# A four-layer graph network on one core: its preparation rebuilt around products of row differences

**Profiler page.** One profiled execution on the slowest core, in us unless ns is written; L12 is line 12 of the kernel. 1 busy time (PEld: TensorE's weight loads), 2 busy tenths in 40 slices (PEclk: granted clock), 3 DMA queues, 4 the chain that ended last, 5 costly groups with the idle time before them and its releaser, 6 DMA issues.

```text
span 3695.6 us, 57830 instructions
## 1 busy us (share of the span) xinstructions
PE 2866.6 (78%) x20785; PEld 2044.6 (55%) x20785; DVE 1895.6 (51%) x4781; ACT 956.9 (26%) x2502; POOL 2428.3 (66%) x2376
## 2 busy tenths in 40 slices
PE   1089988699997999999947766667766656888887
PEld 1045544366665888888836555555555543444444
DVE  4456666423333233333327888888888862333323
ACT  1156656423233333333321111111111120000000
POOL 4766655376653666666617777777777735777776
PEclk9999999899998999999975777777778877999999
DMA  5245445476764777777753333333333346666554
GB/s 153 71 175 177 168 166 175 146 231 215 231 198 154 272 268 263 249 260 265 258 161 78 85 84 85 85 85 87 86 83 86 86 136 239 200 203 206 200 193 142
DMA packets 279772, 619.74 MB, mean 168 GB/s; under 512 B 57668, under 2 KB 189852, under 8 KB 272064
## 3 DMA queue, kind: packets, MB, share of 16 engines
q1 hardware_dynamic: 174112, 370.39, 29.1%
q0 software_dynamic: 105376, 245.58, 23.5%
HBM read 474.28 MB, written 141.49 MB: 167 GB/s over the span
## 4 chain that ended last, share of the span: by engine, by line
PE 47%; DMA 13%; DVE 12%; POOL 11%; issue 9%; ACT 6%; SPq 1%; DVEq 1%; POOLq 0%; ACTq 0%
PE banks L1603 27%; DMA arena<-tab_l,ring_of_rows 7%; POOL arena L418 5%; DMA ring_of_rows<-message_pieces,span_sources 5%; PE banks L456 4%; POOL ring_of_rows L1667 4%; PE banks L1623 3%; PE banks L1621 3%; PE banks L368 2%; DVE arena L395 2%; DVE arena L1120 2%; POOL arena L1524 2%; PE banks L431 2%; PE banks L2203 1%; PE banks L1716 1%
## 5 line engine op out<-in xcount | busy, mean ns | idle before, releaser
L1603 PE MATMUL banks<-arena 128*128 128x384 bf16 (+1 forms) x9212 | 1497.1, 312 | 22.1 <-DMA l_pieces<-arena 11.7
L1603 PEld LDWEIGHTS banks<-arena 128*128 128x128 bf16 x9212 | 882.3, 99 | 451.2 <-issue 51.1
L418 POOL DMA_INDIRECT arena<-tab_l,ring_of_rows x831 | 822.0, 989 | 322.3 <-issue 174.9
L368 PE MATMUL banks<-arena 128*128 x1758 | 454.7, 368 | 316.2 <-DVE arena L395 257.6
L1667 POOL DMA_INDIRECT arena<-h_pieces,span_sources x450 | 448.8, 997 | 275.7 <-PE banks L1623 131.4
L1667 POOL DMA_INDIRECT ring_of_rows<-message_pieces,span_sources x450 | 475.7, 1057 | 205.6 <-issue 109.0
L368 PEld LDWEIGHTS banks<-arena 128*128 128x128 f32 x1758 | 339.6, 250 | 419.0 <-issue 416.8
L1667 POOL DMA_INDIRECT ring_of_rows<-x_pieces,span_sources x270 | 300.0, 1111 | 201.1 <-PE banks L1621 133.4
L1667 POOL DMA_INDIRECT ring_of_rows<-l_pieces,span_sources x270 | 268.5, 995 | 187.4 <-PE banks L1621 90.1
L1621 PE MATMUL banks<-ring_of_rows,arena 128*128 128x384 bf16 x990 | 285.9, 337 | 130.1 <-DMA ring_of_rows<-message_pieces,span_sources 127.3
L1120 DVE SCALAR_TENSOR_TENSOR arena<-arena,ring_of_rows 128x128 f32<-128x128 f32 x831 | 283.5, 341 | 123.1 <-DMA arena<-tab_l,ring_of_rows 121.0
(11 more groups left out here) (244 smaller groups left out, 3164.5 us busy)
## 6 DMA issues: line engine op xcount, KB each, us to landing
arena<-edge_counts SPq DMA_DIRECT2D x82, 896.0 KB
arena<-edge_counts SPq DMA_DIRECT2D x82, 672.0 KB, 4.9
edge_counts<-arena SPq DMA_DIRECT2D x34, 1568.0 KB, 5.9
typed_counts<-arena SPq DMA_DIRECT2D x24, 1568.0 KB, 7.0
arena<-scan_mask SPq DMA_DIRECT2D x208, 128.0 KB, 3.2
arena<-typed_counts SPq DMA_DIRECT2D x24, 896.0 KB
arena<-typed_counts SPq DMA_DIRECT2D x24, 672.0 KB, 5.9
arena<-tab_l,ring_of_rows POOLq DMA_INDIRECT x831, 2.6
```

The costliest lines, as they stand in the source:

```text
L368: T.matmul(place(s, k.bank[:n_banks], cols), k.OH[:, s % OH_RING, :], k.RG[:, bass.ds(base, cols)], start=True, stop=True).then_inc(p.prod ...
L418: k.nc.gpsimd.indirect_dma_start(k.RG3[:, i % RING, at:at + width], None, table, bass.IndirectOffsetOnAxis(ap=k.SRC[:, i:i + 1], axis=0)). ...
L1603: t = T.matmul(k.bank[i % N_SUMS][:, 0:rows.shape[-1]], counts[:, s, :], rows, start=s == 0 and n == 0, stop=s == NT - 1 and n == len(term ...
```

**Starting point.**

| | before |
|---|---|
| median of 3 runs | 3703.29 us (3700.46 to 3703.98) |
| the profiled execution's own time | 3699.62 us |
| its span in the profile | 3695.6 us |
| busy: PE, PEld, DVE, ACT, POOL | 78%, 55%, 51%, 26%, 66% |
| granted TensorE clock over the span | 0.891 of full |

**Computes.**

```python
edge_index = jnp.stack([src, dst])
x = _layernorm(x + L0(x, edge_index, ...))            # segment_sum(h[src], dst), then two dense products
x = _layernorm(x + L1(x, edge_index, ...))            # two rounds of segment_sum of normed rows
x = _layernorm(x + L2(x, edge_weight, src, dst, ...)) # segment_max(messages, dst)
x = _layernorm(x + L3(x, edge_index, edge_type_2, ...)) # segment_sum of messages of two types
```

**Patch.** The boundary rows are no longer gathered. The differences between each row of destinations and the row before it go into a table (`STEPUP`), and products of the comparisons with it add up to the boundary row itself in PSUM, with one more column for the row's number. This is done in two halves of 15 sets, inside the preparation, between the steps that make the step tables, and the record gathers are issued there too, before the flag. The feature pieces go from POOL to DVE. Of the four groups of key tables only the first is turned before the first tile's counting; the other nine turns, each with its copy on ACT, stand in the layer's loop, one at every second step. POOL's row stream of the first layer issues the 14 step-row gathers after its first 14 rows. The 14 gathers for the places of the max pass, and what is made of them, move from the preparation into the loop (the two forms of one table become one). Loads are put in another order, and some are only made in the irregular program.

```diff
-WSETS = SETS + SPANS
+WSETS = SPANS + SETS
+HALF_SETS = WSETS // 2
+WINDOW_CHUNKS = ((0, HALF_SETS - SPANS), (HALF_SETS - SPANS, SETS))
+TURNS = [(a, min(a + 4, SETS // 2)) for a in range(0, SETS // 2, 4)]
+TURN_AT = {4 + 2 * n: (1 + n // 3, n % 3) for n in range(3 * (len(TURNS) - 1))}
+PLACES_AT = 30
...
 def prep_tensor(k, a):
+    def window_rows(half):
+        for c in range(SC):
+            T.wait_ge(k.sem("win_compared"), half * SC + c + 1)
+            for s in range(HALF_SETS):
+                if c == 0 and s % 3 == 0:
+                    T.matmul(k.PS[:, s // 3, 0:3 * (P + 1)], k.CMPW[c][:, s * P:(s + 1) * P], k.NOTHING.to_broadcast([P, 3 * (P + 1)]),
+                             start=True, stop=False)
+                t = T.matmul(k.PS[:, s // 3, s % 3 * (P + 1):(s % 3 + 1) * (P + 1)], k.CMPW[c][:, s * P:(s + 1) * P],
+                             k.STEPUP[:, c, :], start=False, stop=c == SC - 1 and s % 3 == 2)
+            t.then_inc(k.sem("win_counted"), 1)
...
 def prep_vector(k, a):
+    def compare(half):
+        for c in range(SC):
+            if half:
+                V.wait_ge(k.sem("win_counted"), c + 1)
+            V.tensor_scalar(k.CMPW[c], k.THR16[:, half * HALF_SETS * P:(half + 1) * HALF_SETS * P], k.FIRSTW[:, c:c + 1],
+                            None, ALU.is_gt).then_inc(k.sem("win_compared"), 1)
+    def starts(half):
+        sets = slice(half * HALF_SETS, (half + 1) * HALF_SETS)
+        rows = k.PS[:, 0:HALF_SETS // 3, 0:3 * (P + 1)].rearrange("p b (s e) -> p b s e", e=P + 1)
+        V.wait_ge(k.sem("win_counted"), SC * (half + 1))
+        V.tensor_tensor(k.LTW..., rows[:, :, :, 0:P], three(k.THR)..., ALU.is_lt).then_inc(o.sem, o.up())
+        V.tensor_reduce(k.WCNT[:, sets], k.LTW..., AX_X, ALU.add).then_inc(o.sem, o.up())
...
+    V.tensor_copy(k.TKI, TK).then_inc(k.prepared("tile_index")[0], 1)
+    compare(0)
     V.wait_ge(k.sem("gather_boundary_rows"), 16)
     V.tensor_copy(k.BROWF, k.BROWS).then_inc(o.sem, o.up())
...
+    V.tensor_copy(k.CE, CEI).then_inc(k.prepared("bounds")[0], 1)
+    compare(1)
+    starts(0)
+    V.wait_ge(*k.prepared("spread"))
...
+    V.tensor_copy(k.ISI, ISF).then_inc(k.prepared("step_tile")[0], 1)
+    V.wait_ge(*k.prepared("step_tile"))
+    starts(1)
...
+    V.tensor_copy(k.FLAG[:], k.bank[5][0:1, 1:2]).then_inc(k.prepared("flag")[0], 1)
...
 def prep_gpsimd(k, a):
-    for c in range(SC):
-        for rows, src in ((k.DCUR, a["dst_rows"]), (k.DNXT, a["next_rows"])):
-            G.indirect_dma_start(...)
+    G.wait_ge(k.sem("win_starts"), 1)
+    for s in range(SPANS):
+        G.indirect_dma_start(k.RECT[:, s, :], None, k.records, ...).then_inc(k.sem("span_rows"), 16)
+    for n, (first, last) in enumerate(WINDOW_CHUNKS):
+        G.wait_ge(k.sem("win_starts"), n + 1)
+        for s in range(first, last):
+            G.indirect_dma_start(k.RECW[n][:, s - first, :], ...).then_inc(k.sem(f"win_rows_{n}"), 16)
...
-def gpsimd_windows(k):
...
-    for n, (a, b) in enumerate(START_CHUNKS):
-        gathers(f"win_rows_{n}", k.BRW, k.dst_table, k.WTKI, a, b)
...
+def vector_piece(k, i):
+    V.tensor_tensor(k.R1[i % 3][:, 0:b - a, :], k.X[:, a:b, :], k.XP0[:, a:b, 0, :], ALU.subtract).then_inc(k.sem("x_rest"), 1)
+def vector_last_piece(k, i):
+    V.tensor_tensor(k.XP0[:, a:b, 2, :], k.R1[i % 3][:, 0:b - a, :], k.XP0[:, a:b, 1, :], ALU.subtract).then_inc(k.sem("x_lo"), 1)
...
 def dense_vector_l0(k, p):
-    vector_windows(k)
+    vector_spans(k)
+    vector_pieces(k, range(0, EARLY_PIECES))
+    vector_keys(k, 0)
+    vector_pieces(k, range(EARLY_PIECES, len(PIECE_CHUNKS)))
     for half in range(ONEHOT_RING):
         one_hots(half)
     vector_rows_hot(k, p, 0)
     vector_rows_hot(k, p, 1)
+    vector_keys(k, 1)
     count_own(0)
     for n, (kind, j, q) in enumerate(p.order):
+        if n == PLACES_AT:
+            places()
+        if n in (PLACES_AT + 3, PLACES_AT + 7):
+            places_out(n > PLACES_AT + 3)
...
 def dense_tensor_l0(k, p):
     for n, (kind, j, q) in enumerate(p.order):
+        if n in TURN_AT:
+            tensor_turn_table(k, *TURN_AT[n], k.bank[4])
+        if n in (PLACES_AT + 2, PLACES_AT + 6):
+            places(n > PLACES_AT + 2)
...
 def gpsimd_rows(k, p, between=None):
             s, at = SPAN * i + t, SPAN * MANY.index(j) + t
+            if s == n and between:        # the 14 gathers of step rows, in the first layer
+                between()
```

More of the change, by code:

```diff
@@ L109 @@
 SPANS = -(-len(MANY) * SPAN // P)
-WSETS = SETS + SPANS
+WSETS = SPANS + SETS
[4 more added lines that the diff above has]
+PLACES_AT = 30
+PREPARED = ("compared", "tile_index", "bounds", "step_tile", "bad", "flag", "slots", "mask", "bases")
+PREPARED_BY_TENSOR = ("counted", "spread", "bad_summed", "slots_turned")
 SLOTS = {"l0": 14, "l1a": 14, "l1b": 14, "l3": 14}
@@ L1359, with tensor_spans @@
 }
-WINDOW_CHUNKS = ((0, 16), (16, SETS))
-START_CHUNKS = (*WINDOW_CHUNKS, (SETS, WSETS))
 PIECE_CHUNKS = [(t, min(t + 4, NT)) for t in range(0, NT, 4)]
-def tensor_windows(k):
+EARLY_PIECES = 7
+def tensor_spans(k):
     T = k.nc.tensor
-    for c in range(SC):
[L1373 to L1391, removed]
     T.wait_ge(k.sem("span_ready"), 1)
@@ new lines, in tensor_turn_table @@
+def tensor_turn_table(k, n, which, bank):
+    T, (first, last) = k.nc.tensor, TURNS[n]
+    terms = (((k.WKEY, k.IDB), (k.WFAR, k.IDB1024)), ((k.WSRC, k.IDB),),
+             ((k.WKEY, k.IDB), (k.WFAR, k.IDB1024), (k.WTYP, k.IDB128)))[which]
+    for pairs in range(first, last):
+        for m, (part, numbers) in enumerate(terms):
+            t = T.matmul(bank[:, (pairs - first) * P:(pairs - first + 1) * P],
+                         part[:, 2 * pairs:2 * pairs + 2, :].rearrange("p h e -> p (h e)"), numbers, start=m == 0,
+                         stop=m == len(terms) - 1)
+    t.then_inc(k.sem("win_turned"), 1)
@@ new lines, in vector_keys @@
+def vector_keys(k, n):
+    V, o, (a, b) = k.nc.vector, k.order, WINDOW_CHUNKS[n]
+    m = (b - a) * REC
+    dst, src = k.RECW[n][:, :, 0:REC], k.RECW[n][:, :, REC:2 * REC]
+    rel, high, typ, low7 = (wide(x[:, 0:m], REC) for x in (k.WREL, k.WHIGH, k.WTYPE, k.WLOW))
+    V.wait_ge(k.sem(f"win_rows_{n}"), 16 * (b - a))
+    if n:
+        V.wait_ge(k.sem("win_cast"), n)
+    V.tensor_tensor(rel, dst, k.THR[:, SPANS + a:SPANS + b].unsqueeze(2).to_broadcast([P, b - a, REC]), ALU.subtract)
+    V.tensor_scalar(high, src, 7, P // 2 - 1, ALU.logical_shift_right, ALU.bitwise_and)
+    V.tensor_scalar(typ, src, 16, None, ALU.logical_shift_right)
+    V.tensor_scalar(low7, src, P - 1, None, ALU.bitwise_and).then_inc(k.sem("win_split"), 1)
+    V.wait_ge(k.sem("win_split"), n + 1)
+    V.scalar_tensor_tensor(k.WFAR[:, a:b, :], rel, -1.0, rel, ALU.add, ALU.mult)
+    V.scalar_tensor_tensor(k.WKEY[:, a:b, :], high, 2.0, rel, ALU.mult, ALU.add).then_inc(k.sem("win_keyed"), 1)
@@ new lines, in scalar_cast, with scalar_turned_table @@
+def scalar_cast(k, n):
+    A, (a, b) = k.nc.scalar, WINDOW_CHUNKS[n]
+    A.wait_ge(k.sem("win_split"), n + 1)
+    A.copy(k.WTYP[:, a:b, :], wide(k.WTYPE[:, 0:(b - a) * REC], REC))
+    A.copy(k.WSRC[:, a:b, :], wide(k.WLOW[:, 0:(b - a) * REC], REC)).then_inc(k.sem("win_cast"), 1)
+def scalar_turned_table(k, n, which, bank):
+    A, (first, last) = k.nc.scalar, TURNS[n]
+    m, table = min(last * P, PAIRS) - first * P, (k.KT, k.ST16, k.KT1)[which]
+    A.wait_ge(k.sem("win_turned"), 3 * n + which + 1)
+    A.copy(table[:, first * P:first * P + m, :], bank[:, 0:m].unsqueeze(2).to_broadcast([P, m, 2])).then_inc(k.sem("win_copied"), 1)
@@ L1549, with vector_pieces, scalar_middle_piece @@
+def vector_pieces(k, which):
+    for i in which:
+        vector_piece(k, i)
+        if i > which[0]:
+            vector_last_piece(k, i - 1)
+    vector_last_piece(k, which[-1])
+def scalar_middle_piece(k, i):
+    A, (a, b) = k.nc.scalar, PIECE_CHUNKS[i]
+    A.wait_ge(k.sem("x_rest"), i + 1)
+    A.copy(k.XP0[:, a:b, 1, :], k.R1[i % 3][:, 0:b - a, :]).then_inc(k.sem("x_mid"), 1)
 N_SUMS = 2
@@ L1657, in vector_after_step, with gpsimd_rows @@
         vector_rows_hot(k, p, (SPAN * p.from_rows.index(j) + t) // BATCH + 2)
-def gpsimd_rows(k, p):
+def gpsimd_rows(k, p, between=None):
     G, n = k.nc.gpsimd, SLOTS[p.layer]
@@ L1738, in node, with places @@
             products(k, g, lambda q: blocks(k.HT, g, q), [k.w2t0[:]], H, low(g), p.sem(stage))
-    tensor_windows(k)
+    def places(late):
+        if late:
+            T.wait_ge(k.sem("l0_places_copied"), 1)
+        else:
+            T.wait_ge(k.sem("win_copied"), 3 * len(TURNS))
+            T.wait_ge(k.sem("l0_places"), 1)
+        for c in range(4, SC) if late else range(4):
+            t = T.transpose(k.bank[4][:, c % 4 * P:(c % 4 + 1) * P], k.LATER_CUR[:, c * P:(c + 1) * P], k.IDENT)
+        t.then_inc(k.sem("l0_places_turned"), 1)
+    tensor_spans(k)
+    T.wait_ge(k.sem("prep_numbers"), 1)
+    T.wait_ge(k.sem("win_keyed"), 1)
+    T.wait_ge(k.sem("win_cast"), 1)
```

(130 more changed lines are left out.)

429 lines of the change are left out of this document (168 added, 261 removed).

**Predicted.** The prediction took POOL's gathers and subtractions to bound the preparation, then DVE after the change. First slab product 92 us earlier, at about 111 us, less 8 us given back in the first layer: net 84, 3619 us, range 3595 to 3645.

**Effect.** Change in run time: -2.4%.

The changed kernel takes 3614.49 us (median of 4 runs, 3611.91 to 3620.01) where the kernel before, run beside it, takes 3702.69 us: a ratio of 0.9764, with a 95% interval of 0.9747 to 0.9781. Its profiled execution took 3613.41 us, with a span of 3608.6 us and a granted clock of 0.880.

A forecast was written before the change was run, and what follows sets the result against it.

The forecast's parts named there:

- The way to end slower that was named: DVE, the one queue, starves the counted tiles; first product at 180 us, loop loses 35 us, 3716 us; slower given 0.03.
- The chain follows POOL, so each removed gather counts 1.24 us.: Preparation before the first slab product: 30 boundary gathers removed at 1.24 us each save 37 us, 14 step gathers about 25.
- First starts known at 39 us, flag near 60, then DVE alone for 51 us: first slab product at 111 us.: New preparation path: starts at 39 us, 15 gathers to 58, flag, then DVE's work; first slab product 92 us earlier.
- The half comparison was priced at half of 2.13 us: Added in the preparation: 14 half comparisons at half of 2.13 us each, 15 us, partly beside the added products.
- The products behind them, put at 23 us: Added in the preparation: 210 products of 129 columns, 0.11 us apart, 23 us, partly beside the half comparisons.
- the pieces, put at 18 us: After the flag, in DVE's stretch before the first slab product: the feature pieces take 18 us.
- counting and keys of the second chunk, put at 10: After the flag, in DVE's stretch before the first slab product: counting and second-chunk keys take 10 us.
- DVE does POOL's subtractions in 18 us.: In the preparation, POOL's 26 subtractions leave its path; DVE does them at 0.68 us each, 18 us.
- The loop gives 8 us back.: First layer's loop: nine table copies, 14 step gathers (17 us) and DVE's wait at step 30, two thirds hidden, cost 8 us.

**Why the prediction was right, and which of its steps were not.**

The forecast was 3619 us with a range of 3595 to 3645; the kernel takes 3614.5. The direction and the place were right: the time is gained ahead of the first product with a slab of counts. Two things were each off by some 12 to 16 us, in opposite directions: the front was sized 16 us too long, and 12 us were lost in later layers that no term stood for. So that the figure came within 4.5 us is partly luck. The way to end slower that was named, DVE so loaded that the first product comes only at 180 us, did not happen: DVE carries that stretch, but is done at 95 us.

**The main cause** is the shorter preparation. The first slab product starts at 95.2 us and not at 202.7: 107.5 us of preparation are gone. Undone alone in the changed kernel, the parts move that product so: boundary rows gathered by POOL again instead of made by products of row differences, with DVE's counting behind them, 15.7 us later (3632.8 us in all); the 26 subtractions back on POOL, 12.4 us (3627.8 us); the places back ahead of the flag, 15.9 us (3621.4 us). All three undone together, it comes 56.6 us later, at 151.8 us, and the kernel takes 3667.5 us. In the whole time, only all three together and, barely, the boundary gathers are clear of noise (ratios to the kernel before 0.9878 to 0.9911 and 0.9788 to 0.9822, where the changed kernel has 0.9747 to 0.9781); for the other two the intervals overlap, and the place of the product in one trace each is the evidence. So about half of the 107.5 us belongs to these three.

The other 50.9 us are what still separates that kernel from the one before. What differs is the order: loads of the thresholds moved up, window comparisons from 13.8 us beside the step tables (62.6 before), no wait of all engines for the step tables, one table group of four turned before counting starts. By the traces 31.9 us of the 50.9 are gained up to the end of POOL's last subtraction (145.1 us, 177.0 before) and 19.0 behind it, where the tables were turned. Of these only the turns were undone, in a kernel that also had the step rows gathered earlier: turned ahead of the loop they put the first slab product 16.1 us later (110.5 for 94.4). The rest was not undone, so its cause is argued and not shown.

**"The chain follows POOL, so each removed gather counts 1.24 us."** As a price of the gather it held (0.94 busy, 0.30 issue). As a price of the path it did not hold in the changed kernel: 30 gathers more are 37 us of POOL and cost 15.7 (9.1 us of waiting for the rows, 5.2 of counting that DVE now did later), since the path has gone over to DVE, which is busy 37.4 of the 40 us from 60 to 100 us.

**"First starts known at 39 us, flag near 60, then DVE alone for 51 us: first slab product at 111 us."** This is the term that was mis-sized, by 16 us. The first record gather is issued at 32.3 us and the flag (the value that chooses the program) falls at 49.8. The half comparison was priced at half of 2.13 us, but 2.13 us was measured while POOL subtracted; with no subtraction on POOL seven take 4.48 us, 0.64 each, so that all 14 took 9 us and not 15. The products behind them, put at 23 us, took 19.5. From flag to first slab product it took 45.4 us, where 51 were summed: the pieces, put at 18 us, took 17.1 in two blocks, and counting and keys of the second chunk, put at 10, took 6.7.

**"DVE does POOL's subtractions in 18 us."** Right (0.68 us each, 17.1 in all), but one effect was missed: while POOL subtracted, DVE could be kept out altogether. In the kernel before one DVE operation of 0.83 us on the keys lasted 16.09 us, as long as POOL's second run of subtractions, and with the pieces put back on POOL a comparison of 1.21 us lasted 28.57. It cost little, though. In the kernel before the chain of waits goes there from POOL's subtractions to ACT's copies (175.9 us) and not through DVE; with the pieces back on POOL the first slab product waits 3.0 us for DVE, so at most that much of the 12.4 us. The rest is POOL's pace, handed on by ACT, which copies the first tile's counts only behind its part of the pieces.

**"The loop gives 8 us back."** The sum was right: from first slab product to last dense product the first layer takes 520.3 us, 512.4 before. It was put together from 9 us of copies, 17 us of gathers and a wait of DVE, two thirds hidden; the runs show how it divides. Moving the 14 step-row gathers ahead of the row stream (3607.7 us) removes the 5.0 us wait of PE for rows and brings the first group 7.0 us forward, but takes only 1.7 us off this stretch (518.6 us). With the nine table turns out of the loop as well (3625.4 us, since they now stand ahead of it) it is 511.9 us. So the turns and their copies between the counts cost 6.7 us, the gathers hardly anything: two variants with the loop unchanged took 519.5 and 521.3 us, so 1.7 is barely more than chance.

**What was not forecast.** From the last dense product of the first layer to the last slab product of the kernel, in code that the change leaves as it is but for one load of the max pass's places, the profiled executions took 2970.6 us before, 2982.5 after, and 2973.1 to 2987.5 in the six variants. So 11.9 us of the lead are lost there in the profiled pair, and not in one place: the lead is 99.6 us at the end of the first layer, 94.7 where the max pass of the third begins, 92.3 where it ends, 87.7 at the last slab product. The variants scatter by 14 us without a change in that code, so part is chance of the executions; about 2 us of it come from the kernel before's profiled execution, 3.1 us below its median where the changed kernel's is 1.1 below. But the one profile of the kernel before is also the shortest of all eight, so a small true loss is not excluded. This stays open.

**What to carry to other kernels.**

When one engine's queue sets a preparation, taking work off it pays only until the next engine becomes the path: price the parts together, since undone alone each hides behind the others (44 us summed, 56.6 together). Before work is moved "out of the way" into a loop, look for an idle stretch of its own engine: POOL stood idle for 15.6 us before its row stream, and the 14 gathers issued there brought the first group 7.0 us forward, of which 2.5 were left at the end of the layer. Elementwise work split between GpSimd and VectorE was not parallel work here; look for single VectorE instructions that last as long as GpSimd's whole run, and then for what on the path waits for them (here 3.0 us of 28.57).

**What the runs showed of the hardware.**

Three times VectorE was kept out for as long as GpSimd subtracted, not for one instruction but for a whole run of them. In the kernel before (timeline; the rows between are GpSimd's other subtractions):

```profile
160.86 0.83 DVE L1455 SCALAR_TENSOR_TENSOR arena<-arena 128x640 f32<-128x640 f32 x1
161.62 16.09 DVE L1456 SCALAR_TENSOR_TENSOR arena<-arena 128x640 f32<-128x640 int32 x1
161.79 1.17 POOL L1513 TENSOR_TENSOR arena<-x_nodes,arena 128x512 f32<-128x512 f32 x1
...
175.50 1.52 POOL L1519 TENSOR_TENSOR arena<-arena 128x512 bf16<-128x512 f32 x2
...
177.63 0.48 DVE L1457 CAST arena<-arena 128x640 bf16<-128x640 int32 x1
```

The operation that took 16.09 us has the same shape and operation as the one right before it, which took 0.83 us (one input is int32 and not f32; with 1024 columns, and no subtraction on GpSimd, both took 1.22), and it ends 0.7 us behind GpSimd's last subtraction. With the pieces on POOL it was 28.57 us, with all three parts undone 26.23 us. The Trainium skill, page "SBUF — State Buffer", section "Who interferes with whom", says that "A DVE instruction with two SBUF inputs contends with a GpSimd instruction that reads SBUF", and that whoever issues first has the shared ports for the whole instruction. The trace agrees on the contention and goes further: between successive GpSimd instructions VectorE did not get its turn once, and that although its operation is recorded as starting 0.17 us before GpSimd's first subtraction. When VectorE compared one tensor with a column of numbers, again and again (62 to 79 us before), the two took turns instead:

```profile
64.64 12.26 DVE L1415 TENSOR_SCALAR arena<-arena,row_firsts 128x3840 bf16<-128x3840 int16 x6
...
67.73 2.07 POOL L1513 TENSOR_TENSOR arena<-x_nodes,arena 128x512 f32<-128x512 f32 x1
...
80.10 1.15 POOL L1519 TENSOR_TENSOR arena<-arena 128x512 bf16<-128x512 f32 x1
```

A GpSimd subtraction took 2.07 us where it took 1.15 later, and a comparison of 3840 columns 2.04 to 2.13 us where 1920 columns without subtractions beside them take 0.64. Why one pair takes turns and the other does not, no run here shows.

The granted TensorE clock was 0.53 from 80 to 100 us and 1.00 from 100 to 115, that is, mostly at the lower of its two levels (1.2 and 2.4 GHz) and then at the higher. TensorE had been busy 2.72 of the 20 us before and 9.74 in the stretch itself. The first seven slab products took 2.42 us there, seven soon after 1.31.
